# Constant matmuls in front of three waits of TensorE in an AdaLN, attention-MoE and FFN kernel

## The chip, the cores and the metric

The kernel runs on one core of one Trainium2 chip. The metric is device time in microseconds (us) for one execution. The engines are TensorE (PE; its weight loads are PEld), VectorE (DVE), ScalarE (ACT), GpSimd (POOL) and SyncE (SP), each with its own instruction stream; they meet through semaphores.

## The reference

The input x has 8 batches of 256 tokens with 256 features (2048 tokens). Two residual blocks follow one another:

```python
x = x + attn(cond(x, expert_ids))          # "tiles"
x = x + ffn(cond2(x, type_label))          # "networks"
```

`cond` is a two-layer ReLU network, 256 to 1024 to 256, with two low-rank corrections (a common one and one chosen per batch) on each layer:

```python
hidden_i = relu(x @ wi.T + 2*(x @ common_a.T) @ common_b.T + expert_lora(x))
hidden_o = hidden_i @ wo.T + 2*(hidden_i @ common_wo_a.T) @ common_wo_b.T + expert_lora(hidden_i)
```

`attn` is a mixture of experts: a shared MLP and 8 routed ones (top 2, with a capacity of 320 tokens per expert), each with ternary weights and rounded activations. `cond2` runs three ReLU networks of the same size (two shared, one chosen by the batch's type) and mixes them with softmax weights that come from the first token of each batch. `ffn` is a forward FFT, a matrix product with a sparse complex matrix and an inverse FFT, real part, plus a bias.

## The kernel before, in words

Every engine's program is written out by hand in one block (`@block.tensor` and so on), with semaphores (`q.name`) between them; nothing is reordered by a scheduler. Float products are done in three parts, high × high, high × low and low × high, on fp32r tiles.

TensorE works through these stages in this order:

1. `feed` (lines 528 to 593), four passes of 512 tokens each: the first block's ReLU network. In the first pass, PE runs `up_main(0)` and `up_main(1)` (12 matmuls of 512 columns, line 526; they wait for the split weights, `q.w1l`), then `low_rank(0)` (12 matmuls of 256 columns, line 481; it waits for POOL's split of the low-rank weights, `q.a_sp`), then `up_main(2)`. ACT reads the low-rank result (`low_high`, line 904) and goes on to the split of the second layer's weights and the first `h_hi`; DVE writes `h_lo` (line 1305), on which the fourth step of PE waits (`q.hl`).
2. Router, the Fourier matrix `m_hi`, `m_lo` (made of the FFT and the sparse matrix), and the gather order (lines 602 to 660).
3. The MLP loop (lines 720 to 728) over 36 tiles of 128 rows: `turn_rows`, `gate_up`, `turn_hidden` (line 703), `mlp_down` (line 712). The last four tiles are shared ones.
4. `turn_x(0)` (lines 730 to 738): eight transposes of 128×128, two tiles for each of two batches, each half of the features; a transpose waits until DVE's `combine` (lines 1544 and 1546) has added the two routed rows, which POOL fetches with indirect DMAs (line 1907). ACT (`x4_high`, line 1107) and DVE (`x4_low`, line 1551) split each batch's result into `x_hi` and `x_lo`.
5. `mix` (lines 855 to 877), four passes of 512 tokens: 32 steps each of `up` (lines 754 and 758 for the shared networks, 765 for the chosen one) and, two steps later, `down4` (line 784). Step 0 of `up` waits for each batch's `x_lo` by itself; the other steps take all 512 columns.
6. The drain of the last pass: `end_gate1(1)` (line 831), `end_gate2(1)` (line 840), `end_fourier(0)` and `end_fourier(1)` (line 850). `end_fourier(1)` waits for DVE's `z_lo` of the second batch (line 1649). DVE then writes four output rows of tiles (line 1657), and SP stores each (line 456).

PSUM has eight banks. `OB[0]` and `GT` are both bank 3, `HB[1]` is bank 1. At the three places of the change nothing in these banks is still to be read.

The parts that the change touches are `turn_x` and the end of TensorE's program:

Of the kernel before, what the change touches and what calls it, by code (L numbers as in the profile page):

```python
# [18 lines left out]
P = 128  # L19
# [31 lines left out]
def need(eng, sem, value):  # L51

    if not (isinstance(value, int) and value <= 0):
        eng.wait_ge(sem, value)
# [8 lines left out]
def _program(nc, a, ctx):  # L63
# [23 lines left out]
    m_hi = keep.put("m_hi", [P, KD, D], F32R)  # L87
# [40 lines left out]
    ones = r3.put("ones", [P, P], BF16)  # L128
# [88 lines left out]
    bank = [ctx.enter_context(nc.psum_tensor(f"bank{k}", [P, 512], F32)) for k in range(8)]  # L217
# [8 lines left out]
    def sem(name):  # L226
        return ctx.enter_context(nc.semaphore(name))
# [7 lines left out]
    q = namedtuple("Signals", names)(*[sem(n) for n in names])  # L235
# [10 lines left out]
    HB = (0, 1, 2)  # L246
    OB = (3, 4, 5, 2)
    LT, CT, LG, LOW = 6, 7, 6, 7
    QT, GB, YB, HT, DN, RB = 7, (0, 2), (1, 3), 4, 5, 6
    AC, GT, XT = (4, 5), 3, (6, 7)  # L250
# [210 lines left out]
    def _(pe):  # L461
        mm = nc.tensor.matmul

        def w_mean(n, at):

            pe.wait_ge(q.w_abs, WC * n + WC)
            for k in range(2):
                last = mm(bank[at][:, P:P + 2], mean_w[:, :], wsum[:, 2 * k:2 * k + 2], start=k == 0, stop=k == 1)
            last.then_inc(q.w_st, 1)
# [58 lines left out]
        def feed(p, prev, pre):  # L528
# [62 lines left out]
            if pre:  # L591
                pe.wait_ge(q.lowl, p + 2)
            w_mean(2 * p + 1, LOW)

        pe.wait_ge(q.id0, 4)
        feed(0, False, True)
        pe.wait_ge(q.gwok, 2)
# [34 lines left out]
        for o in range(KD):  # L632
            for out_bank, terms in ((0, ((fr, 0), (fi, 1))), (1, ((fi, 0), (fr, 2)))):
                seq = [(w, t, k) for w, t in terms for k in range(KD)]
                for n, (w, t, k) in enumerate(seq):
                    last = mm(bank[out_bank][:, o * D:(o + 1) * D], w[:, k, o * P:(o + 1) * P], dft[:, t, k, :],
                              start=n == 0, stop=n == len(seq) - 1)
# [10 lines left out]
        for m in range(KD):  # L648
            seq = [(w, t, k) for w, t in ((a_re, 0), (a_im, 2)) for k in range(KD)]
            for n, (w, t, k) in enumerate(seq):  # L650
                last = mm(bank[2][:, m * D:(m + 1) * D], w[:, k, m * P:(m + 1) * P], dft[:, t, k, :],
                          start=n == 0, stop=n == len(seq) - 1)
# [53 lines left out]
        def mlp_down(g):  # L706
            pe.wait_ge(q.h_tc, g + 1)
            need(pe, q.y_ok, g)
            seq = [(m, w, k) for m, w in weights(g) for k in range(KI)]
            for n, (m, w, k) in enumerate(seq):  # L710
                lhs = h_t[:, g % 2, k, :] if m is None else (h_ta, h_tb)[m][:, k, :]
                last = mm(bank[DN][:, 0:D], lhs, w[:, GW + k * D:GW + (k + 1) * D], start=n == 0, stop=n == len(seq) - 1)
            last.then_inc(q.dn, 1)
# [6 lines left out]
        for g in range(G + 6):  # L720
# [6 lines left out]
            if 0 <= g - 6 < G:  # L727
                mlp_down(g - 6)

        def turn_x(p):  # L730
            need(pe, q.f_ok, 2 * (p - 1))
            for b in range(2):
                for k in range(KD):
                    for j in range(2):
                        pe.wait_ge(q.comb, 2 * (TP * p + 2 * b + j + 1))
                        last = nc.tensor.transpose(bank[XT[b]][:, k * S + j * P:k * S + (j + 1) * P],
                                                   gat[:, 2 * (2 * b + j), k * P:(k + 1) * P], id_f[:, :])
                last.then_inc(q.xt_ps, 1)

        def up(p, st):  # L740
            n, f = st // KF, st % KF
            fs = slice(f * P, (f + 1) * P)
            out = bank[HB[st % 3]]
            need(pe, q.h4l, SP * p + st - 2)
            if n < 2:
                if f == 0 and isinstance(p, int) and p == 0:
                    pe.wait_ge(q.s_lo, 4 * n + 2)
                seq = [(w, x, k) for k in range(KD) for w, x in hlh(sw1[n], (x_hi, x_lo))]
                if st == 0:
                    for b in range(2):  # L750
                        pe.wait_ge(q.x4l, 2 * p + b + 1)
                        cs = slice(b * S, (b + 1) * S)
                        for m, (w, x, k) in enumerate(seq):
                            last = mm(out[:, cs], w[:, k, fs], x[:, k, cs], start=b == 0 and m == 0, stop=m == len(seq) - 1,  # L754
                                      skip_group_check=True)
                else:
                    for m, (w, x, k) in enumerate(seq):
                        last = mm(out[:, :], w[:, k, fs], x[:, k, :], start=m == 0, stop=m == len(seq) - 1)  # L758
            else:
                b = n - 2  # L760
                if f == 0:
                    pe.wait_ge(q.tsp, 8 * p + 4 * b + 4)
                seq = [(w, x, k) for k in range(KD) for w, x in hlh(tw1[b], (x_hi, x_lo))]
                for m, (w, x, k) in enumerate(seq):
                    last = mm(out[:, 0:S], w[:, k, fs], x[:, k, b * S:(b + 1) * S], start=m == 0, stop=m == len(seq) - 1)  # L765
            last.then_inc(q.hp, 1)

        def down4(p, st):
            n, f = st // KF, st % KF
            pe.wait_ge(q.h4l, SP * p + st + 1)  # L770
            if f == 0 and n < 3:
                need(pe, q.ne_a, 4 * p + n)
                need(pe, q.ne_d, 2 * p + n)
                if n < 2 and isinstance(p, int) and p == 0:
                    pe.wait_ge(q.s_lo, 4 * n + 4)
            h = ring[st % 3]
            for m in range(KD):
                ms = slice(m * P, (m + 1) * P)
                if n < 2:
                    w2, out, opens = sw2[n], bank[AC[m]][:, :], f == 0  # L780
                else:
                    w2, out, opens = tw2[n - 2], bank[AC[n - 2]][:, m * S:(m + 1) * S], f == 0 and m == 0
                for t, (w, x) in enumerate(hlh(w2, h)):
                    last = mm(out, w[:, f, ms], x[:, columns(st)], start=opens and t == 0,  # L784
                              stop=f == KF - 1 and t == 2, skip_group_check=True)
            last.then_inc(q.l2d, 1)

        def gate1(p):
            pe.wait_ge(q.ne_d, 2 * p + 2)
            pe.wait_ge(q.ne_a, 4 * p + 4)  # L790
            for m in range(KD):
                for n, net in enumerate((2, 0, 1)):
                    for k in range(KD):
                        last = mm(bank[GT][:, 2 * m:2 * m + 2], g1_sb[:, n * KD + k, m * P:(m + 1) * P], nets[:, net, k, 0:PR:S],  # L794
                                  start=n == 0 and k == 0, stop=n == 2 and k == KD - 1)
            last.then_inc(q.g1_ps, 1)
# [30 lines left out]
        def end_gate1(b):  # L827
            pe.wait_ge(q.ne_a, 4 * LAST + 3 + b)
            for m in range(KD):
                for k in range(KD):  # L830
                    last = mm(bank[GT][:, 2 * m + b:2 * m + b + 1], g1_sb[:, k, m * P:(m + 1) * P], nets[:, 2, k, b * S:b * S + 1],
                              start=False, stop=k == KD - 1, skip_group_check=True)
            last.then_inc(q.e_g1, 1)
# [9 lines left out]
        def end_fourier(b):  # L843
            for k in range(KD):
                for j in (2 * b, 2 * b + 1):
                    if j == 2 * b:
                        pe.wait_ge(q.e_zl, 2 * b + k + 1)
                    out = bank[FB[j]][:, (j % 2) * D:(j % 2 + 1) * D]
                    for n, (z, w) in enumerate(((z_hi, m_hi), (z_hi, m_lo), (z_lo, m_hi))):
                        last = mm(out, z[:, k, j * P:(j + 1) * P], w[:, k, :], start=k == 0 and n == 0 and (b == 1 or j == 0),  # L850
                                  stop=k == KD - 1 and n == 2, skip_group_check=True)
                    if k == KD - 1:
                        last.then_inc(q.e_f, 1)

        def mix(p, prev, pre):
            for st in range(SP):
                up(p, st)
                if st >= 2:
                    down4(p, st - 2)
                if prev:  # L860
                    if st == 2:
                        gate1(p - 1)
                    if st == 4:
                        gate2(p - 1)
                    if st == 13:
                        fourier(p - 1)
                if pre and st == 25:
                    turn_x(p + 1)
                if not pre:
                    if st == 18:  # L870
                        end_gate1_shared()
                    if st == 26:
                        end_gate1(0)
                    if st == 27:
                        end_gate2(0)
            down4(p, SP - 2)
            down4(p, SP - 1)

        pe.wait_ge(q.g1_in, 48)
        turn_x(0)  # L880
        mix(0, False, True)
        with pe.Fori(1, NP - 1) as p:
            mix(p, True, True)
        mix(NP - 1, True, False)
        end_gate1(1)
        end_gate2(1)
        end_fourier(0)
        end_fourier(1)


# [1093 lines left out]
```

## Time and profile before

| | us |
|---|---|
| median of 3 runs | 617.42 |
| lowest and highest | 617.09, 621.84 |
| the profiled execution | 616.57 |
| its span, first to last instruction | 614.8 |
| mean granted TensorE clock of its span | 0.955 |

The span is what the trace shows; 1.77 us of the profiled execution lie around it. All rows below are from that execution and count from the start of its span. A clock of 1.00 is 2.4 GHz and 0.50 is 1.2 GHz; a mean in between is a stretch in which it changed. In the timeline a row gives the start, the length and the number of instructions that it merges, and in brackets how long the engine had been idle and what ended that.

### The profile page before, as it was taken

Reading aid. Unit: us, or ns where it says so; the run is one execution under the profiler, and the core shown is the slowest. Engines: PE = TensorE matmul, PEld = TensorE weight load, DVE = VectorE, ACT = ScalarE, POOL = GpSimd, SP = SyncE. Lnnn points to the kernel's source line nnn. Section 1 sums busy time; section 2 is a strip of 40 time slices with the busy share of each in tenths; the row PEclk is TensorE's granted clock in tenths of the full one; section 3 lists DMA queues with packets and bytes.
Section 4 is the critical chain, followed back from the end, with each engine's and each line's share of the span. In section 5 each row is a group of like instructions: output and inputs, shape, how many; then the busy total and the mean of one; then the engine's idle time right before and its main releaser. Section 6 shows DMA issues by size and latency. Waiting matters only on the chain.

```text
span 614.8 us, 10214 instructions
## 1 busy us (share of the span) xinstructions
PE 544.9 (89%) x3294; PEld 458.9 (75%) x3294; DVE 401.5 (65%) x787; ACT 286.6 (47%) x602; POOL 168.9 (27%) x315
## 2 busy tenths in 40 slices
PE   3899999998836787886599999999999999999995
PEld 2797989897722454554388898888988889988895
DVE  2798897985797999997454534665346653565335
ACT  3646464655405678987244235252353523524232
POOL 2405133241307888656640033000330001000000
PEclk9899999998778999999599999999999999999998
DMA  7662644435061002444361204222152220222101
GB/s 234 209 221 75 190 143 139 142 113 186 17 206 34 19 18 79 141 134 124 126 197 62 75 18 112 78 69 64 56 115 75 68 98 4 69 68 69 35 2 34
DMA packets 28172, 60.25 MB, mean 98 GB/s; under 512 B 4642, under 2 KB 15268, under 8 KB 28004
## 3 DMA queue, kind: packets, MB, share of 16 engines
q1 hardware_dynamic: 25268, 52.07, 26.7%
q0 software_dynamic: 2176, 5.52, 3.6%
q10 hardware_dynamic: 688, 2.16, 1.0%
q8 instruction: 21, 0.34, 0.2%
q14 instruction: 19, 0.16, 0.1%
HBM read 53.96 MB, written 5.78 MB: 97 GB/s over the span
## 4 chain that ended last, share of the span: by engine, by line
PE 70%; DVE 9%; POOL 8%; issue 5%; ACT 3%; SPq 2%; DMA 1%; DVEq 0%; ACTq 0%; POOLq 0%
PE bank L784 22%; PE bank L758 14%; PE bank L571 8%; PE bank L765 7%; PE bank L526 6%; POOL xg L1849 2%; DVE hf L1500 2%; SPq L349 1%; PE bank L811 1%; POOL gat L1907 1%; PE bank L794 1%; PE bank L754 1%; PE bank L481 1%; POOL mst L1874 1%; PE bank L548 1%
## 5 line engine op out<-in xcount | busy, mean ns | idle before, releaser
L1664 DVE SCALAR_TENSOR_TENSOR ring_lo<-bank,ring_hi 128x512 fp32r<-128x512 f32 (+1 forms) x128 | 71.1, 556 | 108.6 <-ACT ring_hi L1163 108.4
L1163 ACT ACTIVATE ring_hi<-bank 128x512 fp32r<-128x512 f32 (+1 forms) x128 | 62.8, 491 | 142.2 <-PE bank L758 73.9
L784 PE MATMUL bank<-ring_hi,sw 128*128 128x512 f32 x256 | 90.5, 394 | 0.3 <-issue 0.3
L758 PE MATMUL bank<-x_hi,sw 128*128 128x512 f32 x240 | 86.4, 404 | 0.0
L784 PEld LDWEIGHTS bank<-ring_hi,sw 128*128 128x128 f32 x256 | 48.5, 189 | 12.2 <-issue 1.1
L758 PEld LDWEIGHTS bank<-x_hi,sw 128*128 128x128 f32 x240 | 46.0, 191 | 10.6
L1611 DVE TENSOR_TENSOR tw_lo<-raw,tw_hi 128x1024 fp32r<-128x1024 f32 x32 | 39.1, 1223 | 22.2 <-ACT tw_hi L1140 22.2
L1912 POOL TENSOR_TENSOR xs<-gat,bias_b 128x1024 f32<-128x1024 f32 (+1 forms) x4 | 9.6, 2390 | 157.4 <-DVE gat L1546 157.4
L784 PE MATMUL bank<-ring_lo,sw 128*128 128x512 f32 x128 | 50.7, 396 | 0.0
L758 PE MATMUL bank<-x_lo,sw 128*128 128x512 f32 x120 | 48.2, 401 | 0.0
L1140 ACT CAST tw_hi<-raw 128x1024 fp32r<-128x1024 f32 x32 | 33.6, 1049 | 27.3 <-DMA raw<-in_wo 27.3
L526 PE MATMUL bank<-x_hi,w_hi 128*128 128x512 f32 x64 | 28.8, 450 | 13.3 <-DVE w_lo L1259 9.6
L703 PEld LDWEIGHTS bank<-id_f,hf 128*128 128x128 f32 x144 | 16.5, 145 | 32.0 <-DVE hf L1507 17.2
L703 PE MATMUL bank<-id_f,hf 128*128 128x128 f32 x144 | 23.4, 286 | 18.5 <-ACT h_t L1076 13.2
L571 PE MATMUL bank<-w_hi,h_hi 128*128 128x288 f32 x128 | 38.7, 302 | 0.0
L571 PE MATMUL bank<-w_hi,h_lo 128*128 128x288 f32 x128 | 37.8, 295 | 0.0
L571 PE MATMUL bank<-w_lo,h_hi 128*128 128x288 f32 x128 | 37.6, 294 | 0.0
L784 PE MATMUL bank<-ring_hi,tw_hi 128*128 128x256 f32 x128 | 36.3, 283 | 0.9 <-DVE nets L1561 0.9
L765 PE MATMUL bank<-x_hi,tw_hi 128*128 128x256 f32 x128 | 36.6, 286 | 0.0
L784 PE MATMUL bank<-ring_lo,tw_hi 128*128 128x256 f32 x128 | 36.1, 282 | 0.0
L1907 POOL DMA_INDIRECT gat<-y_d,gidx x32 | 33.1, 1033 | 10.9 <-issue 8.5
L765 PE MATMUL bank<-x_lo,tw_hi 128*128 128x256 f32 x128 | 36.0, 281 | 0.0
(298 smaller groups left out, 1459.9 us busy)
## 6 DMA issues: line engine op xcount, KB each, us to landing
raw<-in_wi SPq DMA_DIRECT2D x16, 512.0 KB, 3.7
raw<-in_wo SPq DMA_DIRECT2D x16, 512.0 KB, 4.3
w_raw<-in_gT SPq DMA_DIRECT2D x10, 512.0 KB, 4.6
w_odd<-in_gT SPq DMA_DIRECT2D x8, 512.0 KB, 4.7
raw<-in_sw SPq DMA_DIRECT2D x8, 512.0 KB, 3.9
b_raw<-in_b SPq DMA_DIRECT2D x7, 384.0 KB, 3.9
w_raw<-in_dT SPq DMA_DIRECT2D x5, 512.0 KB, 3.6
y_d<-ys SPq DMA_DIRECT2D x20, 128.0 KB, 2.1
```

Source lines behind the costliest of these rows:

```text
L526: mm(bank[HB[f % 3]][:, :], w[:, k, fs], x[:, k, :], start=k == 0 and n == 0, stop=False, skip_group_check=True)
L571: last = mm(bank[OB[j]][:, 0:UP], h[:, f, j * P:(j + 1) * P], w[:, f, c0:c0 + UP], start=f == 0 and n == 0, stop=False, skip_group_check=True)
L703: last = nc.tensor.transpose(bank[HT][:, k * P:(k + 1) * P], hf[:, g % NB, k * P:(k + 1) * P], id_f[:, :])
L758: last = mm(out[:, :], w[:, k, fs], x[:, k, :], start=m == 0, stop=m == len(seq) - 1)
L765: last = mm(out[:, 0:S], w[:, k, fs], x[:, k, b * S:(b + 1) * S], start=m == 0, stop=m == len(seq) - 1)
L784: last = mm(out, w[:, f, ms], x[:, columns(st)], start=opens and t == 0, stop=f == KF - 1 and t == 2, skip_group_check=True)
L1140: cp(split_dst(tw1, tw2, c // 4, c % 4, 0), raw[c % 2][:, :]).then_inc(q.thi, 1)
L1163: fn(ring[st % 3][0][:, c], bank[HB[st % 3]][:, c], ACT.Relu).then_inc(q.h4h, 1)
L1500: stt(hf[:, g % NB, :], bank[YB[g % 2]][:, :], scale, g_sb[:, g % 2, :], ALU.mult, ALU.mult).then_inc(q.hmul, 1)
L1611: tt(lo, raw[c % 2][:, :], hi.bitcast(F32), ALU.subtract).then_inc(q.tsp, 1)
L1664: stt(lo[:, c], bank[HB[st % 3]][:, c], 0.0, hi[:, c].bitcast(F32), ALU.max, ALU.subtract).then_inc(q.h4l, 1)
L1907: g.indirect_dma_start(gat[:, n, :], None, y_d, bass.IndirectOffsetOnAxis(ap=gidx[:, n:n + 1], axis=0)).then_inc(gath[n // 2], 16)
```

## The change

A helper `idle_products(n, at, lhs, rhs)` multiplies two constant tiles n times into one bank and signals nobody. It is called with:

- 80 products of `ones` (128×128, bf16) into bank 3 ahead of the first `feed`, behind a wait for the tenth of POOL's constants (`q.built`);
- 6 products of `m_hi` (512 columns, fp32r) into bank 3 ahead of `turn_x(0)`, and 6 more in `turn_x(0)` ahead of the wait of each of the four transposes with k = 0; for the later passes `turn_x` is as it was;
- 2 such products into bank 1 behind the last `mix`, and 8 between `end_fourier(0)` and `end_fourier(1)`.

That is 120 products, each with its weight load. No other engine's program changes.

```diff
@@ block.tensor
         mm = nc.tensor.matmul
+
+        def idle_products(n, at, lhs, rhs):
+
+            for _ in range(n):
+                mm(bank[at][:, 0:rhs.shape[-1]], lhs, rhs, start=True, stop=True)
...
+        pe.wait_ge(q.built, 10)
+        idle_products(80, OB[0], ones[:, :], ones[:, :])
         pe.wait_ge(q.id0, 4)
         feed(0, False, True)
...
+        fixed = m_hi[:, :, :].rearrange("p k d -> p (k d)")
+
         def turn_x(p):
             need(pe, q.f_ok, 2 * (p - 1))
             for b in range(2):
                 for k in range(KD):
                     for j in range(2):
+                        if isinstance(p, int) and p == 0 and k == 0:
+                            idle_products(6, GT, m_hi[:, 0, 0:P], fixed)
                         pe.wait_ge(q.comb, 2 * (TP * p + 2 * b + j + 1))
...
         pe.wait_ge(q.g1_in, 48)
+        idle_products(6, GT, m_hi[:, 0, 0:P], fixed)
         turn_x(0)
         mix(0, False, True)
         with pe.Fori(1, NP - 1) as p:
             mix(p, True, True)
         mix(NP - 1, True, False)
+        idle_products(2, HB[1], m_hi[:, 0, 0:P], fixed)
         end_gate1(1)
         end_gate2(1)
         end_fourier(0)
+        idle_products(8, HB[1], m_hi[:, 0, 0:P], fixed)
         end_fourier(1)
```

TensorE between the MLP loop and the networks, in the program of before (`gat` holds the combined rows, `id_f` the identity, `sw` the shared networks' weights):

```order
L703 MATMUL bank<-id_f,hf 128x128 x4
L712 MATMUL bank<-wq_s,h_t 128x256 x8
L736 MATMUL bank<-id_f,gat 128x128 x8
L754 MATMUL bank<-x_hi,sw 128x256
L754 MATMUL bank<-x_lo,sw 128x256
```

The eight transposes stood in one row. The same place of TensorE in the changed program, where line 467 is the helper's:

```order
L710 MATMUL bank<-id_f,hf 128x128 x4
L719 MATMUL bank<-wq_s,h_t 128x256 x8
L467 MATMUL bank<-m_hi 128x512 x12
L747 MATMUL bank<-id_f,gat 128x128
L467 MATMUL bank<-m_hi 128x512 x6
L747 MATMUL bank<-id_f,gat 128x128 x3
L467 MATMUL bank<-m_hi 128x512 x6
L747 MATMUL bank<-id_f,gat 128x128
L467 MATMUL bank<-m_hi 128x512 x6
L747 MATMUL bank<-id_f,gat 128x128 x3
L765 MATMUL bank<-x_hi,sw 128x256
L765 MATMUL bank<-x_lo,sw 128x256
```

The first, second, fifth and sixth transpose now have 12, 6, 6 and 6 products in front of them. TensorE's first instructions in the changed program (`ones` is the constant tile, `x_hi` and `w_hi` the first real operands):

```order
L460 UNCONDITIONAL_BRANCH
L467 MATMUL bank<-ones 128x128 x80
L531 MATMUL bank<-x_hi,w_hi 128x512
L531 MATMUL bank<-x_lo,w_hi 128x512
L531 MATMUL bank<-x_hi,w_lo 128x512
```

Before, the branch was followed at once by the first real matmul.

## Rows read from the trace of the kernel before

**Rows 1.** The page: span, clock by slices, chain that ended last by engine.

```profile
span 614.8 us, 10214 instructions
...
PEclk9899999998778999999599999999999999999998
...
PE 70%; DVE 9%; POOL 8%; issue 5%; ACT 3%; SPq 2%; DMA 1%; DVEq 0%; ACTq 0%; POOLq 0%
```

**Rows 2.** Timeline, 0 to 27 us: POOL's constants and TensorE's first matmuls.

```profile
1.54 0.29 POOL L1737 TENSOR_SCALAR_AFFINE_SELECT triu<-triu 128x128 bf16<-128x128 bf16 x1
...
9.60 0.77 PE L526 MATMUL bank<-x_hi,w_hi 128*128 128x512 f32 x1 [9.60 <-DVE w_lo L1259]
...
13.15 0.63 PE L526 MATMUL bank<-x_hi,w_lo 128*128 128x512 f32 x1
...
13.90 0.40 PE L526 MATMUL bank<-x_lo,w_hi 128*128 128x512 f32 x1
...
14.13 0.40 PE L526 MATMUL bank<-x_hi,w_lo 128*128 128x512 f32 x1
...
16.70 0.33 PE L481 MATMUL bank<-x_hi,a_hi 128*96 128x256 f32 x1 [2.17 <-POOL a_lo L1752]
...
22.94 0.50 PE L526 MATMUL bank<-x_hi,w_hi 128*128 128x512 f32 x1 [0.96 <-DVE h_lo L1305]
```

**Rows 3.** Windows: busy us of PE, PEld, DVE, ACT, POOL; then clock, DMA.

```profile
17.00:18.00 1.00, 1.00 (x8) 1.00 (x7) 0.97 (x2) 0.00 (x0) 0.00 (x0) 0.59 0.91 336
...
20.00:21.00 1.00, 1.00 (x4) 0.78 (x4) 0.97 (x2) 1.00 (x1) 0.00 (x0) 0.70 1.04 273
```

**Rows 4.** Timeline in the MLP loop: a pair of bf16 matmuls of 128 columns.

```profile
248.65 0.27 PE L683 MATMUL bank<-id_b,xg 128*128 128x128 bf16 x2
```

**Rows 5.** Windows around the hole between tiles and networks.

```profile
290.00:291.00 1.00, 0.54 (x4) 0.39 (x3) 0.78 (x2) 0.49 (x1) 0.69 (x2) 0.62 0.60 183
...
307.00:308.00 1.00, 1.00 (x5) 0.83 (x4) 0.76 (x2) 0.43 (x1) 0.69 (x2) 0.84 0.37 90
```

**Rows 6.** Timeline, 283 to 312 us: the hole and the first network steps.

```profile
293.25 1.01 PE L712 MATMUL bank<-wq_s,h_t 128*128 128x256 bf16 x4 [0.67 <-DVE xs L1517]
...
295.84 0.45 PE L736 MATMUL bank<-id_f,gat 128*128 128x128 f32 x1 [1.58 <-DVE gat L1546]
...
299.14 1.39 PE L736 MATMUL bank<-id_f,gat 128*128 128x128 f32 x4 [2.85 <-DVE gat L1546]
...
301.37 0.48 DVE L1546 SCALAR_TENSOR_TENSOR gat<-gat,wts,xs 128x256 f32<-128x256 f32 x1
...
301.91 0.90 PE L736 MATMUL bank<-id_f,gat 128*128 128x128 f32 x3 [1.38 <-DVE gat L1546]
...
302.85 0.58 ACT L1107 CAST x_hi<-bank 128x512 fp32r<-128x512 f32 x1 [2.19 <-PE bank L736]
...
303.47 0.69 DVE L1551 TENSOR_TENSOR x_lo<-bank,x_hi 128x512 fp32r<-128x512 f32 x1 [1.01 <-ACT x_hi L1107]
...
305.66 0.63 PE L758 MATMUL bank<-x_hi,sw 128*128 128x512 f32 x1
...
306.09 0.63 PE L758 MATMUL bank<-x_lo,sw 128*128 128x512 f32 x1
```

**Rows 7.** Timeline, 598 to 615 us: the drain.

```profile
604.03 1.05 PE L831 MATMUL bank<-nets,g_sb 128*128 128x1 f32 x8 [0.68 <-ACT nets L1120]
...
607.41 0.28 PE L850 MATMUL bank<-m_hi,z_lo 128*128 128x256 f32 x1
...
610.00 0.39 PE L850 MATMUL bank<-m_hi,z_hi 128*128 128x256 f32 x1 [2.31 <-DVE z_lo L1649]
...
610.71 1.86 DVE L1657 SCALAR_TENSOR_TENSOR xs<-bank,gl,xs 128x256 f32<-128x256 f32 x4
...
611.64 0.42 PE L850 MATMUL bank<-m_hi,z_lo 128*128 128x256 f32 x1
```

## The prediction, made before the changed kernel ran

> **What bounds the kernel now.** I read the page first, for the span, the clock and the chain that ended last; then the timeline at the three places where the change puts products; then the windows around each move of the clock. The page shows a span of 614.8 us, of which the chain spends 70% on PE, and a clock that stands at 9 or more tenths in most slices, with a 5 near the middle and an 8 at the end [rows 1]. PE is the bound, and half clock costs only where PE's work lies on the chain.
>
> At the start [rows 2], PE waits 9.6 us for the first weights. The matmuls that follow are 0.63 us long until 13.15 and 0.40 us from 13.90 on: PE worked at 1.2 GHz first and rose to 2.4 GHz at about 13.6. (The clock column reads 1.00 from the span's start, so here the length of a matmul is the better witness.) The two lengths go with starts 0.43 us apart at half clock, as at 305.66 and 306.09 [rows 6], and 0.23 us apart at full, as at 13.90 and 14.13; 256 columns take half of either. PE then waits 2.17 us for POOL's a_lo, starts the low-rank products at 16.70, and the clock falls to half shortly after 17 (0.59 as the mean of that microsecond) and comes back at about 20.6 (0.70 in the microsecond from 20) [rows 3]. PE's next stage waits for DVE's h_lo until 22.94 [rows 2].
>
> Between tiles and networks the clock falls at 290.2 and returns at 307.3 [rows 5]. In between, PE runs the last down projection from 293.25 to 294.26, then single transposes that wait for DVE's combined rows, of which the last is ready at 301.85 (301.37 plus 0.48), then the first network products, all at half clock [rows 6]. In the drain PE waits up to 610.00 for z_lo, and its last matmul is 0.42 us long: half clock again [rows 7].
>
> **The change part by part.**
>
> Start: 80 products of 128 columns in bf16, ahead of the first real matmul. They wait for POOL's tenth constant, at 1.54 plus 0.29, so they begin at 1.9 [rows 2]. The trace has a 128-column bf16 pair in 0.27 us with 0.22 us for one, so some 0.055 us apart at full clock [rows 4], and an estimated 0.11 at half. All 80 at half take 8.8 us and end at 10.7; with a rise after about 4 us (37 at 0.11, 43 at 0.055) they end at 8.3. The first real matmul keeps its 9.60. If the clock is then full, the 12 products of 512 columns take 12 × 0.23 = 2.8 us in place of some 4.9 and end at 12.4, not 14.5. But the next one waits for a_lo until 16.70 whatever PE does: the 2.1 us go into a longer wait, 4.3 us. If the clock falls as it did before, at 17.2, the gain is 0. If it stays full, the 12 low-rank products end some 0.8 us sooner, and ACT, DVE and the row at 22.94 with them: −0.8. If it is low from the first, the four that ran at full clock lose 4 × 0.1, less what their overlap gives back: +0.3. I take 0, since the nearest row, the fall at 17.2 after a shorter wait, is against staying full. Should all products run at half clock, the 12 end at 10.7 + 5.1 = 15.8, still ahead of 16.70: the hole hides them.
>
> On this place the Trainium skill speaks against the change: "TensorE: Matmul & The Clock Gate", section "Why this matters for your kernels", asks for no idle gaps between bursts of matmuls, or the engine goes back to half clock. By that rule the longer wait is worse, so the start costs the 0.3 above; by the row alone, 0.
>
> Hole: 12 products of 512 columns ahead of the first transpose, then 6 ahead of the second, fifth and sixth, as the order shows. They begin at 294.26, where PE was free. When does the clock rise? In this trace it rose 4.0 us after PE resumed (9.60 to 13.6), 3.9 (16.70 to 20.6) and 5.4 (301.91 to 307.3) [rows 2, 3, 5, 6]. PE has worked here since 293.25, which puts the rise at 297.2 to 298.7; I take 297.4 (4.1). By then 3.1/0.43 = 7.3 products are out, the other 4.7 take 1.1 us to 298.5; the first transpose (0.1), six products (1.4) to 300.0; three transposes (0.35); six products to 301.7; one transpose; six to 303.2; three transposes, out by 303.7. Before, the last transpose ended at 302.81 and ACT took it at 302.85; so ACT is 0.9 late. DVE's x_lo moves from 303.47 to 304.4 and ends at 305.05; the second half of the first step, 6 × 0.115, ends at 305.85, where before the next step began at 305.66. So far 0.2 is lost. What is given back is after that: PE worked at half clock from 305.66 to 307.3, which does the work of 0.83 us at full clock, so the old kernel stood at 306.5 in full-clock terms. Sum: 305.85 − 306.5 = −0.6. From there PE has no hole to speak of, so this reaches the end.
>
> That the products hold the transposes back is no row of before, as nothing stood in front of them. The Trainium skill, same page, section "Part 2: What happens when you issue a matmul", says that matmuls stay in program order and only weight loads are pulled ahead. If a ready transpose could pass the products, nothing would be late at 302.85 and the sum here would be −1.5 in place of −0.6.
>
> Drain: two products ahead of the gate of the second half, which waits 0.68 us for ACT [rows 7]; 2 × 0.23 = 0.46 fits, and the clock is full there: 0. Eight products after the row at 607.41 take 8 × 0.23 = 1.8 us and end at 609.4, before z_lo at 610.00; at half clock 3.4 us would end at 611.0, +1.0. If they hold the clock, the last matmuls end about 0.5 us sooner; but DVE's four output rows take 1.86 us from 610.71, and 4 × 0.48 is 1.92, so they already stand nearly without a hole. I take −0.1.
>
> Sum: 0 − 0.6 − 0.1 = −0.7. The profiled execution took 616.57 us (the span and 1.77 around it), so it would be 615.9; the median of the runs shown is 617.42, 0.85 above it, and gives 616.7.
>
> **Rivals.**
> 1. The products make the hole longer: slower. Place: the 18 products between transposes, in front of rows that are ready. Every microsecond that the clock rises later than 297.4 costs 0.5 us, so from a rise at 298.7 on the change loses. With a rise at 301.5: −0.6 + 0.5 × 4.1 = +1.4, 618.8. For it: the 5.4 us above, and that the transposes' waits came between. Against it: two of three rises came after 4.0 us or less. A second fall in these waits prices alike.
> 2. The start backfires: after a wait of 4.3 us the clock is already low at 16.70, +0.3 on the sum, 617.0. For it the longer wait; against it that the low-rank products began at full clock after 2.17 us. (The section of the Trainium skill named at the start place would expect this one.)
> 3. The start pays: the clock stays full through the low-rank products, −0.8 more, 615.9. Against it the fall at 17.2.
> 4. The change does not do what it says: the clock moves as before and the products fit their waits, 617.4.
> 5. No rise at all in the hole: 30 × 0.43 = 12.9 us from 294.26, with eight transposes 308.8 in place of 302.8, +6.0: 623.4. Against it: half clock never outlasted such a run of matmuls in the rows above.
>
> **How the numbers follow.** Chances: forecast 0.50, rival 1 0.22, rival 2 0.12, rival 3 0.07, rival 4 0.06, rival 5 0.03. The range goes from rival 3 with some 0.5 us between executions (615.4) to rival 1 (618.9). A measurement of this kernel tells about 1%, 6.2 us, from no change: only rival 5 reaches that, with 0.02 of its chance, and 0.01 is left for a gain that no row shows; 0.97 is within 1%.
>
> **What would show it.** Right: the first matmul of 512 columns is 0.40 us long at 9.60, PE's wait for a_lo is about 4.3 us, the row of 22.94 stands still; in the hole the clock is full before 298.7, ACT's second x_hi starts near 303.7 and the next network step by 305.9, at full clock; the last matmul is 0.28 us long. Wrong: the first real matmul after 9.6, a clock that is low at 300 to 304, a network step later than 306.5, or a move of more than 1 us before 290.

## The result: 614.97 us for 618.54 us

| | kernel before | changed kernel |
|---|---|---|
| median of the comparison, 10 executions each (us) | 618.54 | 614.97 |
| lowest and highest (us) | 617.09, 622.89 | 613.17, 617.16 |
| the profiled execution (us) | 616.57 | 615.97 |
| its span (us) | 614.8 | 614.2 |
| mean granted clock of its span | 0.955 | 0.969 |

The ratio is 0.9947, with a 95% interval of 0.9921 to 0.9973. (Ratios leave out executions that count as slow, more than 1.5% above the fastest of their kernel; some of the long executions spoken of below are among these, so medians over all executions stand beside them.) The forecast of 616.7 us was 1.7 us too high, and the result lies below its range, which began at 615.4. Yet the two profiled executions differ by 0.6 us, where the forecast had 0.7. What the forecast lacked is therefore not in this pair of profiles: by the ratio the change gave 3.3 us, and the forecast 0.7.

The page of the changed kernel: span, clock by slices, chain by engine.

```profile
span 614.2 us, 10453 instructions
...
PEclk9899999999778999999999999999999999999999
...
PE 69%; POOL 9%; DVE 9%; issue 6%; ACT 3%; SPq 2%; DMA 1%; DVEq 0%; ACTq 0%; POOLq 0%
```

The 5 in the middle and the 8 at the end [rows 1] are gone. The start, in the timeline of TensorE of the changed kernel:

```profile
1.89 7.29 PE L467 MATMUL bank<-ones 128*128 128x128 bf16 x80 [1.89 <-POOL triu L1751]
...
9.98 0.47 PE L531 MATMUL bank<-x_hi,w_hi 128*128 128x512 f32 x1 [0.80 <-issue]
...
12.62 0.40 PE L531 MATMUL bank<-x_hi,w_lo 128*128 128x512 f32 x1
...
16.74 0.34 PE L486 MATMUL bank<-x_hi,a_hi 128*96 128x256 f32 x1 [3.72 <-POOL a_lo L1766]
...
17.94 0.41 PE L486 MATMUL bank<-x_hi,a_hi 128*96 128x256 f32 x1
...
22.96 0.50 PE L531 MATMUL bank<-x_hi,w_hi 128*128 128x512 f32 x1 [0.94 <-DVE h_lo L1319]
```

The first real matmul begins at 9.98 and not at 9.60. The matmuls from there on run at full clock now (0.40 us in place of 0.63), and the wait for a_lo takes all of the gain: 3.72 us instead of 2.17. The low-rank matmuls fall to half clock on the way (0.41 us from 17.94), as before, and the row that waits for h_lo stands at 22.96, where it stood at 22.94 [rows 2].

The hole, in the timeline of the changed kernel:

```profile
293.07 1.01 PE L719 MATMUL bank<-wq_s,h_t 128*128 128x256 bf16 x4 [0.67 <-DVE xs L1531]
293.73 3.23 PE L467 MATMUL bank<-m_hi 128*128 128x512 f32 x12
...
296.80 0.27 PE L747 MATMUL bank<-id_f,gat 128*128 128x128 f32 x1
296.83 1.64 PE L467 MATMUL bank<-m_hi 128*128 128x512 f32 x6
...
299.84 0.55 PE L747 MATMUL bank<-id_f,gat 128*128 128x128 f32 x3 [1.37 <-DVE gat L1560]
300.14 1.63 PE L467 MATMUL bank<-m_hi 128*128 128x512 f32 x6
...
301.60 0.27 PE L747 MATMUL bank<-id_f,gat 128*128 128x128 f32 x1
...
303.10 0.49 PE L747 MATMUL bank<-id_f,gat 128*128 128x128 f32 x3
...
303.62 0.59 ACT L1121 CAST x_hi<-bank 128x512 fp32r<-128x512 f32 x1 [2.62 <-PE bank L747]
...
304.24 0.69 DVE L1565 TENSOR_TENSOR x_lo<-bank,x_hi 128x512 fp32r<-128x512 f32 x1 [1.95 <-ACT x_hi L1121]
...
305.80 0.40 PE L769 MATMUL bank<-x_hi,sw 128*128 128x512 f32 x1
```

And its windows (PE, PEld, DVE, ACT and POOL busy, then clock, DMA share, GB/s):

```profile
294.00:295.00 1.00, 1.00 (x6) 0.80 (x5) 0.88 (x2) 0.00 (x0) 0.81 (x1) 0.89 0.55 164
...
307.00:308.00 1.00, 1.00 (x6) 0.82 (x5) 0.76 (x2) 1.00 (x3) 0.80 (x1) 1.00 0.39 115
```

The clock is back at 294.2, in the first products, not at 307.3 [rows 5]. Whether the products brought it back at that moment is not shown: they had run for 0.5 us only, and in a later profile of the changed kernel (with 6 added products, below) it is back at 293.6, 1.1 us ahead of the first product:

```profile
293.00:294.00 1.00, 0.67 (x4) 0.69 0.86 283
...
294.69 3.01 PE L467 MATMUL bank<-m_hi 128*128 128x512 f32 x12
```

(The window shows PE busy, then clock, DMA share, GB/s.) That the filled hole keeps the clock up is shown: in all seven profiles without the products it returned for good between 305.1 and 310.9, in all ten with them by 298.0.

The products then stand in front of ready rows: ACT takes the second half of x at 303.62 instead of 302.85, and the first network step of 512 columns starts at 305.80 instead of 305.66, but at 0.40 us per matmul instead of 0.63 [rows 6]. The gate of the first pass, 75 us on, begins at 379.0 instead of 379.6. (The gate is 12 matmuls of two columns in the program; the trace lists them as 24.)

The drain, from the timelines of TensorE and VectorE of the changed kernel:

```profile
606.93 2.03 PE L467 MATMUL bank<-m_hi 128*128 128x512 f32 x8
609.39 0.39 PE L861 MATMUL bank<-m_hi,z_hi 128*128 128x256 f32 x1 [0.44 <-DVE z_lo L1663]
...
610.80 0.28 PE L861 MATMUL bank<-m_hi,z_lo 128*128 128x256 f32 x1
...
610.11 1.66 DVE L1671 SCALAR_TENSOR_TENSOR xs<-bank,gl,xs 128x256 f32<-128x256 f32 x4
```

The last matmul is 0.28 us long and no longer 0.42 [rows 7]. From the start of the second gate's matmuls to the end of the span it takes 10.8 us in either kernel (614.2 − 603.43 and 614.8 − 604.03): nothing is gained.

### The profile page after: what moved, and what is told of

It is laid out like the page before. It is cut to its first block, busy times and chain, and to the rows that moved or that the text cites. A ratio compares the mean times of both kernels' runs of the same rounds, so it can differ in the third digit from the quotient of the medians.

```text
span 614.2 us, 10453 instructions
## 1 busy us (share of the span) xinstructions
PE 555.8 (90%) x3414; PEld 468.9 (76%) x3414; DVE 401.7 (65%) x787; ACT 286.6 (47%) x602; POOL 168.7 (27%) x315
## 4 chain that ended last, share of the span: by engine, by line
PE 69%; POOL 9%; DVE 9%; issue 6%; ACT 3%; SPq 2%; DMA 1%; DVEq 0%; ACTq 0%; POOLq 0%
PE bank L795 22%; PE bank L769 14%; PE bank L576 8%; PE bank L776 7%; PE bank L531 7%; POOL xg L1863 3%; SPq L349 1%; PE bank L822 1%; POOL mst L1888 1%; PE bank L805 1%; POOL mst L1894 1%; DVE hf L1514 1%; PE bank L553 1%; PE bank L486 1%; DMA gat<-y_d,gidx 1%
## 5 line engine op out<-in xcount | busy, mean ns | idle before, releaser
L776 PE MATMUL bank<-x_hi,tw_lo 128*128 128x256 f32 x128 | 35.9, 280 | 0.0
L795 PE MATMUL bank<-ring_hi,tw_lo 128*128 128x256 f32 x128 | 35.8, 280 | 0.0
```

## The experiments

Theory A: the executions of the kernel before differ among themselves, and the first profile caught a short one. Rivals: the missing 2.6 us (3.3 less 0.7) come from one of the three places (S the start, H the hole, D the drain). The first four kernels ran on one chip with 35 executions of the kernel before (median 617.96, 614.37 to 622.99) and 12 of each of their own. The later kernels ran in three more groups, each on another chip, with 29 or 35 executions of the kernel before beside them (medians 618.14, 618.52 and 618.26).

**The kernel before again** (no edit).

> The kernel before, unchanged, for a second profile. Theory A (executions of the kernel before differ in where the clock falls and rises, and the first profile caught a short one): the span differs from 614.8 us by 1 us or more, and the difference stands in stretches at half clock at the start, in the stage from 150 to 200 us, or in the hole. Theory B (the clock moves at the same places in every execution): the span is within 0.5 us of 614.8 and every stage ends where it did.

Median 617.61 (613.39 to 621.25), and a profiled execution of 621.25 with a span of 619.5 us, 4.7 longer than the first. The page's clock line of this execution:

```profile
PEclk9999999998768899997699997999989999899998
```

The kernel is the same, but the clock now also falls in the networks, near the slices with 7, 8 and 8 on the right. The windows around the gate in passes two, three and four (PE busy, clock, DMA share, GB/s):

```profile
379.00:383.00 4.00, 4.00 (x21) 0.64 0.70 241
383.00:387.00 4.00, 4.00 (x10) 0.50 0.40 113
387.00:391.00 4.00, 4.00 (x23) 1.00 0.49 161
457.00:461.00 4.00, 4.00 (x25) 0.71 0.75 221
461.00:465.00 4.00, 4.00 (x11) 0.50 0.31 86
...
535.00:539.00 4.00, 4.00 (x26) 0.77 0.71 230
539.00:543.00 4.00, 4.00 (x16) 0.80 0.42 121
```

and of the first profile of the kernel before:

```profile
383.00:387.00 4.00, 4.00 (x13) 0.65 0.33 114
...
461.00:465.00 4.00, 4.00 (x21) 1.00 0.31 90
```

The changed kernel's first profile has the same fall there, and the one with the products of the drain alone has none:

```profile
383.00:387.00 4.00, 4.00 (x12) 0.58 0.26 79
...
383.00:387.00 4.00, 4.00 (x19) 1.00 0.31 109
```

What TensorE did there, in the timeline of the second profile of the kernel before:

```profile
377.94 3.10 PE L794 MATMUL bank<-nets,g_sb 128*128 128x2 f32 x24
380.91 0.77 PE L758 MATMUL bank<-x_hi,sw 128*128 128x512 f32 x1
381.48 0.63 PE L758 MATMUL bank<-x_lo,sw 128*128 128x512 f32 x1
...
387.47 0.40 PE L758 MATMUL bank<-x_lo,sw 128*128 128x512 f32 x1
```

The clock falls while or just after PE runs the gate's 24 matmuls of two columns, and the network steps behind it run at 0.63 us per matmul until 387. PE counts as busy all the while. From the first gate to the second it is 75.4 us without a fall (379.6 to 455.0 with the drain's products alone), 77.0 with a short one of 3.4 us (379.6 to 456.6 in the first profile), 78.6 with a long one of 6.8 us (377.9 to 456.5 here). Theory A holds in that executions differ by where the clock falls, but not as to the place: it named the start, the stage from 150 to 200 us and the hole. Three falls make 6.4 us more from the first gate to the drain than the one short fall of the first profile (230.8 and 224.4 us), more than the 4.7 by which the spans differ. The profiles of all kernels here agree on what the falls cost. From the start of the first gate to the end of the span:

| falls between the first gate and the drain | us | profiles |
|---|---|---|
| none | 233.6 to 233.7 | 6 |
| one of 3.4 us | 235.2 to 235.3 | 6 |
| two of 6.8 us and one of 3.4 | 241.5 to 241.6 | 3, all of kernels with the unsplit gate and an empty hole |

(Two more, with 6 and 13 added products, had three and two short falls, and took 238.4 and 237.4 us.) Of the 144 executions of the kernel before that ran beside the other kernels 20 took less than 616 us, 70 from 616 to 619.5, and 54 more than that.

**Each of the three places alone**: the changed kernel without its products at the other two places.

> The 80 products at the start alone. Theory S (the start gives the 2.6 us that the forecast lacked): 2 us or more faster than the kernel before, and the row that stood at 22.94 us is earlier than in other executions of the kernel before. Theory H (the hole gives it): within 1 us of the kernel before. Theory D (the drain): within 1 us.

> The 30 products of the hole alone. Theory H: 2 us or more faster than the kernel before, with the first network step of 512 columns at full clock. Theory S and theory D: 0.6 us faster, as the forecast had it, within 1 us of the kernel before.

> The two products and the eight products of the drain alone. Theory D: 1.5 us or more faster than the kernel before. Theories S and H: 0.1 us faster, not to be told from the kernel before.

Medians: start 617.50 (ratio 0.9979, interval 0.9946 to 1.0013), hole 616.44 (0.9966, 0.9933 to 0.9999), drain 616.82 (0.9984, 0.9944 to 1.0024), beside 617.61 (0.9971, 0.9942 to 1.0001) for the unchanged kernel itself. By the intervals none is told from the other, so these runs settle no place by their medians, and none gained what its theory asked for (2 us, 2 us and 1.5 us). The hole came nearest: 1.5 us, or 1.95 by the medians of the spans (614.25 and 616.2), since its executions have up to 3.0 us around the span where the others have 1.8. Above 619.5 us lie 2, 0 and 4 of 12, and none of the hole's is above 618.89. That alone proves little, for of the 12 of the unchanged kernel itself only one lies there.

**The gate split.** Theory G: the falls at the gate make the long executions. Rival R: the start and the router stage do. The gate's matmuls are laid in two halves behind two steps:

```diff
-                    if st == 2:
-                        gate1(p - 1)
+                    if st in (2, 3):
+                        gate1(p - 1, st - 2)
```

with `gate1(p, m)` doing one half of the hidden units, and ACT's `gate_hidden` and DVE's `gate_spread` at step 3.

> The kernel before with the gate's 12 matmuls split over two steps of the networks (6 after step 2, 6 after step 3; the two that read the result move by one step). Theory G (what makes executions of the kernel before long are falls of the clock at this gate, in up to three passes): no half-clock stretch at the gate, passes 75.0 us apart, no execution above 619.5 us, median about 1.5 to 2 us below the kernel before. Rival R (the long executions come from the start and the router stage): executions above 619.5 us stay as frequent as in the kernel before, median within 0.5 us.

Median 617.29, 613.59 to 619.48; the kernel before had 618.14 beside it, 13 of 35 above 619.5. Windows and timeline at the gates (pass two, then three and four):

```profile
383.00:387.00 4.00, 4.00 (x25) 1.00 0.72 214
...
461.00:465.00 4.00, 4.00 (x26) 1.00 0.39 129
...
539.00:543.00 4.00, 4.00 (x23) 1.00 0.61 151
```

```profile
382.50 1.39 PE L795 MATMUL bank<-nets,g_sb 128*128 128x2 f32 x12
...
386.60 1.39 PE L795 MATMUL bank<-nets,g_sb 128*128 128x2 f32 x12
```

Full clock at every gate, and the long executions are gone, as theory G said and rival R did not, though the longest, 619.48, is only just below the line. The median came down by 0.85 us, less than the 1.5 to 2 expected; this profile has a fall from 583.9 to 587.3, in the last pass, that was not there before. It stands right behind the last pass's own gate, 16 matmuls of two columns from 581.65 to 583.49, which the edit left whole:

```profile
583.00:587.00 4.00, 4.00 (x24) 0.62 0.01 2
```

The run with products that fit the waits (below) has such a fall at the same place, from 580.3 to 583.7.

**The changed kernel again, and with the gate split.** Theory M: the products of the hole move the moment at which the gate meets the clock. Rival C: the 3.3 us were chance.

> The changed kernel again, for a second profile and more executions. Theory M (the products of the hole move the moment at which the gate meets the clock, so that long falls there get rarer): no execution above 619 us, median 2 to 3.5 us below the kernel before, at most one short half-clock stretch at the gates. Rival C (the 3.3 us were the chance of ten executions): median within 1 us of the kernel before, and long executions among them.

> The changed kernel with the gate split as in the other run. Theory G with M: 0 to 1 us below the changed kernel, since most of the falls at the gate are gone already; passes 75.0 us apart; 2.5 to 4 us below the kernel before. Rival R: as the changed kernel.

The changed kernel: median 616.51 (612.61 to 619.17; ratio 0.9979, 0.9951 to 1.0006), 1.6 us below the kernel before, and no fall at a gate in its profile, where the first had a short one: between what theory M and rival C had said. All 22 executions of the changed kernel have a median of 615.56, against 618.36 of 144 of the kernel before: 2.8 us. Above 619.5 us lie none of the 22, nor of the 12 with the hole alone, against 54 of 144. With the gate split: 614.89 (613.00 to 617.57; 0.9972, 0.9943 to 1.0001), 1.6 us below the changed kernel beside it, where 0 to 1 was expected. The kernel before with the split gate, in the same group, had 617.29: with the gate mended in both, the products are still worth 2.4 us.

**Products that fit the waits.**

```diff
-                            idle_products(6, GT, m_hi[:, 0, 0:P], fixed)
+                            idle_products((6, 9, 2, 3)[2 * b + j], GT, m_hi[:, 0, 0:P], fixed)
...
                     up_main(1)
+                    idle_products(14, OB[0], w1_hi[:, 0, 0:P], x_hi[:, 0, :])
                     low_rank(0)
```

on top of the split gate.

> The changed kernel with the split gate, products that fit the waits of the hole (12, 9, 2 and 3 ahead of the four transposes in place of 12, 6, 6 and 6) and 14 products of 512 columns of real operands ahead of the low-rank matmuls. If the 18 products between transposes cost the 0.9 us that the forecast gave them: ACT takes the second half of x about 302.6 instead of 303.6, 1 us gained. If the start's second wait is what lets the clock fall at 17.2: full clock in the low-rank matmuls and 0.6 to 0.8 us gained there. Both: 1.5 to 2 us below the run with the split gate alone. If neither: as that run.

Median 614.46 (612.62 to 616.10; ratio 0.9944, 0.9914 to 0.9974), 0.4 below the changed kernel with the split gate. Its timeline in the hole:

```profile
302.38 0.27 PE L748 MATMUL bank<-id_f,gat 128*128 128x128 f32 x1
...
303.20 0.55 PE L748 MATMUL bank<-id_f,gat 128*128 128x128 f32 x3
...
303.79 0.59 ACT L1124 CAST x_hi<-bank 128x512 fp32r<-128x512 f32 x1 [1.09 <-PE bank L748]
```

In this execution the whole MLP ended 2.4 us later than in the first profile of the changed kernel; from its last matmul to the first network matmul it is 7.4 us instead of 9.3 (8.6 with the split gate and the first counts). That the cut counts gave this is not shown: the same stretch takes 8.3, 7.4, 7.3 and 7.4 us in four profiles without any products there, and 9.6 in the last run below, which has the same cut counts. The low-rank matmuls ran at full clock (1.00 as the mean of 18 to 19 us), and the fall came later, from 23.9 to 27.4. The row that waits for h_lo stood at 23.06, but a_lo had come later too, at 17.67 in place of 16.70:

```profile
17.67 0.33 PE L486 MATMUL bank<-x_hi,a_hi 128*96 128x256 f32 x1 [1.71 <-POOL a_lo L1769]
```

From the one row to the other it is 5.39 us, where the kernel before has 6.24: 0.85 less, as rival 3 of the forecast had it. Whether such a gain reaches the end is not shown.

**Added work in the networks.** If the moment decides, useless work ahead of the gates must change how often they fall. The edit, with n = 5 and 10 on the kernel before, and 3, 6, 10 and 13 on the changed one; 0.23 us of PE each:

```diff
                 up(p, st)
+                if st == 16 and not prev:
+                    idle_products(n, GT, m_hi[:, 0, 0:P], fixed)
```

> The kernel before with 5 useless products of 512 columns (1.15 us of PE) in the first pass of the networks, at step 16, far from every wait. Theory M (how long an execution takes hangs on the moment at which the gate of the networks meets the clock): the gate is reached about 73.4 to 74.5 us after the clock's return instead of 72.3 to 73.4, where the only execution without a fall stood (73.35); long falls get rare, few or no executions above 620.5 us, and the median is not above the kernel before in spite of the added work. Rival W (work is work): 1.15 us slower in the median, long executions as frequent as before.

> The same with 10 products (2.3 us of PE). Theory M: the gate comes 74.6 to 75.7 us after the clock's return, near where a short fall was seen with the hole filled (84.8); short falls of the clock at the first gate in most executions, long ones in few; median 2 to 4 us above the run with 5 products. Rival W: 2.3 us slower than the kernel before in the median, 1.15 above the run with 5 products.

> The changed kernel with 10 useless products (2.3 us of PE) at the same place. Theory M: the moment is moved off where the change had put it, and falls at the gates come back: more than 2.3 us slower than the changed kernel, executions above 619.5 us among them. Rival W: 2.3 us slower than the changed kernel, spread as there, none or one above 620 us.

> The changed kernel with 3 useless products of 512 columns (0.7 us of PE) in the first pass of the networks. Theory M (the moment decides): in at least one of the three delays a fifth or more of the executions is 5 us or more above the shortest ones, with long falls at the gates. Rival K (a full clock through the hole and the first steps keeps the long falls away, whatever the moment): 0.7 us above the changed kernel (about 616.5 us), none 5 us above the shortest.

> The same with 6 products (1.4 us of PE). Theory M: as said for the run with 3. Rival K: 1.4 us above the changed kernel (about 617.2 us), none 5 us above the shortest.

> The same with 13 products (3.0 us of PE). Theory M: as said for the run with 3. Rival K: 3.0 us above the changed kernel (about 618.8 us), none 5 us above the shortest.

| kernel | products | added (us) | median (us) | lowest, highest | above 619.5 | above its kernel without |
|---|---|---|---|---|---|---|
| before | 0 | 0 | 618.36 (144) | 612.22, 623.72 | 54 | |
| before | 5 | 1.15 | 620.04 | 615.56, 626.20 | 6 of 12 | +1.7 |
| before | 10 | 2.3 | 620.93 | 617.80, 624.43 | 8 of 12 | +2.6 |
| changed | 0 | 0 | 615.56 (22) | 612.61, 619.17 | 0 | |
| changed | 3 | 0.7 | 618.14 | 614.12, 620.58 | 4 of 12 | +2.6 |
| changed | 6 | 1.4 | 620.20 | 616.02, 623.71 | 8 of 12 | +4.6 |
| changed | 10 | 2.3 | 617.63 | 615.82, 618.89 | 0 of 12 | +2.1 |
| changed | 13 | 3.0 | 621.37 | 617.56, 622.63 | 8 of 12 | +5.8 |

On the kernel before, theory M failed as it was put: with 5 products the long executions did not get rarer, and 1.7 us is near rival W's 1.15; with 10 the 2.6 us are near its 2.3. With 10 products on the changed kernel it failed too: +2.1, tight, as W had it. So the moments that I had read off five profiles were not good enough to say which delay helps. The other three delays of the changed kernel speak clearly: 0.7, 1.4 and 3.0 us of work cost 2.6, 4.6 and 5.8, while 2.3 us cost 2.1. Work alone would have grown with n. One rival stands untested: these three ran in one group on another chip, without the changed kernel itself beside them; only the kernel before ran there, and it was as elsewhere (618.26). Of the 12 executions 4, 5 and 1 are 5 us or more above the shortest of their kernel. By the count alone that is no sign, as in the changed kernel's own second run 4 of 12 are. What speaks against rival K, that a full clock in the hole keeps the long falls away whatever the moment, are the medians and the windows at the three gates with 6 products:

```profile
383.00:387.00 4.00, 4.00 (x13) 0.65 0.36 119
...
461.00:465.00 4.00, 4.00 (x13) 0.59 0.35 110
...
535.00:539.00 4.00, 4.00 (x17) 0.62 0.46 143
```

The hole was filled in this execution and its clock was back at 293.6, and the clock fell at every gate. Each of these falls is a short one, of 3.4 us; a long one stands in no profile with a filled hole. So a full clock in the hole does not keep the short falls away; that it keeps the long ones away is not refuted. The profile with 3 products has one short fall, that with 13 has two, that with 10 has none.

**Only what pays.** The kernel before with the split gate and the hole's products as cut to the waits, nothing at the start and in the drain.

> The kernel before with the split gate and the hole's products cut to its waits (12, 9, 2 and 3), and nothing at the start or in the drain. If the products at the start and in the drain bring nothing: within 0.7 us of the run with all of them (614.5 us), 3 to 4 us below the kernel before. If the start or the drain brings a part: 1 us or more above that run.

Median 614.00 (611.44 to 616.02); ratio 0.9923, interval 0.9889 to 0.9957, 4.5 us below the kernel before that ran beside it (618.52), the best of the study. It is 0.46 us below the run with everything, on another chip: no gain by the start or the drain is seen. Its span is 609.7 us, with full clock at the gates:

```profile
383.00:387.00 4.00, 4.00 (x23) 1.00 0.62 159
...
461.00:465.00 4.00, 4.00 (x19) 1.00 0.42 136
```

## Why the prediction missed

- **The start, 0**: right in size, not in every step. 80 products ended at 9.2, but the first real matmul came at 9.98 and not at 9.60, which the forecast had named as a sign of being wrong; it cost nothing, as a_lo came at 16.74. The wait for a_lo was 3.72 us, not 4.3, and the clock fell at 17.7 as it had at 17.2. ACT took the low-rank result at 18.82 instead of 19.17, but then waited for PE, whose next matmuls ran at half clock until 21.1. The Trainium skill ("TensorE: Matmul & The Clock Gate", section "Why this matters for your kernels") warned of the idle gap; the trace agrees that the clock fell, 3.72 us of waiting ahead of it, but the 0.3 us that the forecast priced it at did not show.
- **The hole, −0.6**: right in the profiled pair (the gate of the first pass moved from 379.6 to 379.0), with some luck: two of its parts were off and made up for each other. The clock rose at 294.2 and not at 297.4, and the second row came at 299.78 (299.30 plus 0.48) and not at 299.1, after PE had waited 1.37 us. Over all profiles, from the MLP's last matmul to the first gate, less the added products, it is 84.9 us on average in seven without the products of the hole and 84.3 in eight with 30 of them, but the seven lie between 83.6 and 87.0. The transpose whose row was ready at 300.69 stood behind six products until 301.60. Matmuls keep to program order, as the Trainium skill says in "TensorE: Matmul & The Clock Gate", section "Part 2: What happens when you issue a matmul"; the trace agrees.
- **The drain, −0.1**: nothing was gained.
- **The step that failed** was the last of the sum: "the median of the runs shown is 617.42, 0.85 above it, and gives 616.7", with "some 0.5 us between executions" in the range. It took one execution's clock as that of every execution, though the three times that it went by already held 621.84 beside 617.09 and 617.42. The kernel before runs from 612.2 to 623.7 us. What sets its long executions is a place whose instructions the change does not touch and the forecast never priced: the gate of the networks, where the clock fell in one pass of the first profile and in three of the second, at 1.6 us for a short fall and 3.2 for a long one. A row of the first profile showed the short fall at 382.4 to 385.8, and I passed over it because PE was busy there.
- Above 619.5 us lie none of 34 executions with the hole filled and the gate whole (22 of the changed kernel, 12 with the hole alone), against 54 of 144. Rarer falls at the gates are thus a part of the 2.8 us. How large a part is open: with the gate split in both kernels, the products are still worth 2.4 us (614.89 and 617.29). The 0.6 of the hole and the 1.6 of the one fall seen in the last pass would add up to nearly that, but one profile of each kernel does not show how often that fall comes. That the moment of the gate decides is supported by the delays, whose cost does not grow with n, but not shown, as they ran on two chips. Which moment is a bad one, and whether the change's was picked or lucky, the runs do not settle: neither delay of the kernel before nor the one of 2.3 us did what I expected of it. How the rest of the spread comes about was not studied: in the profiles the MLP's last matmul ended anywhere between 291.3 and 297.4 us.

## What to carry to other kernels

Look at several executions before you price a change in a fraction of a percent: one profile is one draw, and a spread in the list of times is a fact to explain first. Fill a wait with products only up to where the waited-for row comes; each one in front of a ready instruction is paid. A gain that hangs on when a fragile place meets the clock can be undone by a microsecond of unrelated work; mending the place is the safer way: of 48 executions with the split gate none lies above 619.5 us. Whether they would stand added work was not run, and a second such place, the gate of the last pass, was left as it was.

## What the runs showed of the hardware

The clock fell with PE busy by the profile in every microsecond: in the second profile of the kernel before, 4.00 of 4.00 us from 379 to 383 and from 383 to 387, at 0.64 and 0.50 of full clock, in and behind the gate's matmuls of two columns. With the gate in two halves it fell there in none of four profiles. The advice of the Trainium skill ("TensorE: Matmul & The Clock Gate", section "Why this matters for your kernels") against idle gaps was kept here, and that was not enough: the profile shows no gap. Useless matmuls raise the clock like real ones: with 80 products of constants ahead of it, the first stretch of real matmuls ran at 0.40 us each from 10.29 on, where it had taken 0.63 until 13.15. In the hole they kept it up. And added work can cost more than itself: with 6 products of 0.23 us the changed kernel's median was 4.6 us higher, though on another chip.
